# Attention probabilities turned by VectorE blocks and DMAs, with scores two pairs ahead

## The edit

The scores stay in PSUM, and the exponentials are written over them there. VectorE turns them in blocks of 32 x 32 from PSUM into blkT (four instructions a pair); 16 DMAs a pair, from SBUF to SBUF on SyncE's queue, place the blocks in blkP. ScalarE copies blkP into the high part and GpSimd subtracts for the low part; probsT has two buffers, blkT and blkP one each. Scores of a pair are computed two steps ahead instead of one. The chunks of scores are 384, 384, 384 and 449 columns instead of 400, 400, 400 and 401. The splitting of the next context on GpSimd is cut into parts and spread over the steps of a batch. In the last batch some weight transposes come earlier.

```diff
-    CW = (SL - 1) // NC
+    CW = 3 * P
-    SLP = NC * CW + 2
+    SLP = SL + 1
+    Q = P // 32
+    blkT = sb("blkT", [P, Q, NJ, 32], at=xn_at)
-    probs = sb("probs", [P, 2, SL])
-    probsT = sb("probsT", [P, 2, NJ, P], F32R)
+    blkP = sb("blkP", [P, Q, NJ, 32])
+    probsT = sb("probsT", [P, 2, 2, NJ, P], F32R)
...
+            def step(b, t, first, last):                      # SyncE
+                g = b * NT + t
+                sp.wait_ge(blk_ready, g + 1)
+                if not (first and t == 0):
+                    sp.wait_ge(p_ready, g)
+                for a in range(Q):
+                    for c in range(Q):
+                        sp.dma_start(blkP[32 * c:32 * c + 32, a, :, :], blkT[32 * a:32 * a + 32, c, :, :]
+                                     ).then_inc(p_loaded[t % 2], 16)
...
+            def p_low(b, t):                                  # GpSimd
+                pool.wait_ge(p_hi, b * NT + t + 1)
+                pool.tensor_tensor(probsT[:, t % 2, 1, :, :].rearrange("p j (a i) -> p a j i", a=Q), blkP[:],
+                                   probsT[:, t % 2, 0, :, :].rearrange("p j (a i) -> p a j i", a=Q).bitcast(F32),
+                                   ALU.subtract).then_inc(p_ready, 1)
...
-            def t_hi(b, t, i, last):                          # ScalarE
-                act.wait_ge(ring_filled, t_base(b, t, last) + i + 1)
-                act.activation(probsT[0:rows, 0, j0:j1, :].rearrange("p j n -> p (j n)"),
-                               ps[0:rows, ring_bank(i), 0:(j1 - j0) * P], ACT.Copy).then_inc(ring_hi, 1)
+            def p_high(b, t, first):
+                act.wait_ge(p_loaded[t % 2], (b * (NT // 2) + t // 2 + 1) * 16 * Q * Q)
+                if not (first and t < 2):
+                    act.wait_ge(av_filled, b * NT + t - 1)
+                act.activation(probsT[:, t % 2, 0, :, :].rearrange("p j (a i) -> p a j i", a=Q), blkP[:], ACT.Copy
+                               ).then_inc(p_hi, 1)
...
-            def t_lo(b, t, i, last):                          # VectorE
-                dve.wait_ge(ring_hi, t_base(b, t, last) + i + 1)
-                dve.tensor_tensor(probsT[0:rows, 1, j0:j1, :].rearrange("p j n -> p (j n)"),
...
+            def blocks(b, t, g):
+                dve.wait_ge(exp_first, g + 1)
+                if not (isinstance(g, int) and g == 0):
+                    dve.wait_ge(p_loaded[(t + 1) % 2], (b * (NT // 2) + (t + 1) // 2) * 16 * Q * Q)
+                for n in range(NC - 1):
+                    dve.transpose(blkT[:, :, 3 * n:3 * n + 3, :].rearrange("p c j i -> p j c i"),
+                                  ps[:, SC + n, 0:CW].rearrange("p (j c k) -> p j c k", c=Q, k=32))
+                dve.wait_ge(exp_done, g + 1)
+                dve.transpose(blkT[:, :, JA:NJ, :].rearrange("p c j i -> p j c i"),
+                              ps[:, SC + NC - 1, :].rearrange("p (j c k) -> p j c k", c=Q, k=32)).then_inc(blk_ready, 1)
...
-            def probs_transposes(b, t, i, last):              # TensorE
-                pe.wait_ge(ring_freed, t_base(b, t, last) + i - 1)
...
-                pe.wait_ge(exp_done, g + 1)
...
+                if more:
+                    pe.wait_ge(blk_ready, g + 2)
+                    pe.wait_ge(qp_ready, g + 3)
+                    for n in range(NC):
...
                         scores_chunk(n)
...
+                        if n == 1 + spread and before:
+                            o_transposes(g - 1)
+                    if before:
+                        by_wv(pt, g - 1)
...
                 pe.wait_ge(ctx_ready, b + 1)
+                pe.wait_ge(p_ready, g + 1)
                 for j in range(NJ):
```

More of the change, by code:

```diff
@@ L46, in perceiver_layer @@
     SCALE = float(DH) ** -0.5
-    assert NC * CW + 1 == SL and CW % 2 == 0 and SQ == DH and 0 < JR < P and NT == 8
-    GROUPS = [(0, 4), (4, 8), (8, 12), (12, NJ)]
+    assert CL < SL < CL + 512 and SLP % 2 == 0 and SQ == DH and 0 < JR < P and NT == 8 and NJ - JA == Q
     CTG = [(0, 2), (2, 4), (4, 6), (6, 8), (8, 10), (10, 11), (11, 12), (12, NJ)]
-    NG, NCT = len(GROUPS), len(CTG)
-    RING = NT * NG + NCT
-    CT_STEP = NT - 2
+    NCT = len(CTG)
+    CT_STEP = NT - 3
     CT_AT = (0, 1, 5, 8, 11)
     CT_EARLY = len(CT_AT)
-    CT_NEED = [next(i for i, c in enumerate(CTG) if c[1] * P >= min((n + 1) * CW + 2 * (n == NC - 1), JF * P + 1)) + 1
+    CT_NEED = [next(i for i, c in enumerate(CTG) if c[1] * P >= (n + 1) * CW or c[1] == NJ) + 1 if n < NC - 1 else NCT
                for n in range(NC)]
@@ L86, in perceiver_layer @@
     rowsum = sb("rowsum", [P, 2])
-    rinv = sb("rinv", [P, 2])
+    rinv = sb("rinv", [P, 4])
     warm = sb("warm", [P, 8])
@@ L94, in perceiver_layer @@
     xnT = sb("xnT", [P, 2, KD, TOK], F32R)
+    blkT = sb("blkT", [P, Q, NJ, 32], at=xn_at)
+    tail_at = place[0] - 4 * KD * TOK
+    o_lo = sb("o_lo", [P, D], at=tail_at)
+    o_sb = sb("o_sb", [P, D], at=tail_at + 4 * D)
+    oT = sb("oT", [P, KD, P], at=tail_at + 8 * D)
+    bo_row = sb("bo_row", [P, D], at=tail_at + 12 * D)
     heads_at = place[0]
@@ L147, in perceiver_layer @@
     sg, gs, hf = (sb(name, [P, 2, HT], at=gate_at + 8 * n * HT) for n, name in enumerate(("sg", "gs", "hf")))
-    assert WVs_end - heads_at >= 3 * F4 + 4 * HD and q2_at >= raw_at and q2_at + 8 * W4 <= s1_at + 4 * NJ * 2 * D
+    assert WVs_end - heads_at >= 3 * F4 + 4 * HD and q2_at >= raw_at - 4 * D * 2 and q2_at + 8 * W4 <= s1_at + 4 * NJ * 2 * D
     assert raw_at + 4 * W4 <= s1_at and gate_at + 24 * HT <= q2_at + 8 * W4
@@ L186, in perceiver_layer @@
         ring_filled, ring_hi, ring_freed = sem("ring_filled"), sem("ring_hi"), sem("ring_freed")
-        scores_filled, row_max, neg_max, exp_done, sum_done, rinv_ready = (
-            sem("scores_filled"), sem("row_max"), sem("neg_max"), sem("exp_done"), sem("sum_done"), sem("rinv_ready"))
+        scores_filled, row_max, neg_max, exp_first, exp_done, sum_done, rinv_ready = (
+            sem("scores_filled"), sem("row_max"), sem("neg_max"), sem("exp_first"), sem("exp_done"), sem("sum_done"), sem("rinv_ready"))
+        blk_ready, p_loaded = sem("blk_ready"), [sem(f"p_loaded{n}") for n in range(2)]
+        p_hi, p_ready = sem("p_hi"), sem("p_ready")
         av_filled, olo_ready, o_ready = sem("av_filled"), sem("olo_ready"), sem("o_ready")
@@ L206, in perceiver_layer @@
         WT_N = 16 + 9
+        WT_EARLY = 3
         FFN_N = 2 * NM
@@ L245, in ct_base, with after, acc_bank @@
         def ct_base(b):
-            return 0 if isinstance(b, int) and b == 0 else b * RING - NG
-        def t_base(b, t, last):
-            return NCT + b * RING + t * NG + (NCT if t > CT_STEP and not last else 0)
+            return b * NCT
+        def after(b, t, n):
+            return (b, t + n) if t + n < NT else (b + 1, t + n - NT)
+        def acc_bank(t, last):
+            return TP if last and t == NT - 2 else ACC
         def ring_bank(n):
@@ L294, in _, with load_nat @@
             load_raw(1)
[L295 to L303, removed]
+            def load_nat(n, w):
                 sp.dma_start(nat[n][:], w.rearrange("h p d -> (h p) d").rearrange("(r p) d -> p r d", p=P)
                              ).then_inc(nat_loaded, 16)
+            def step(b, t, first, last):
[7 more added lines that the diff above has]
+                                     ).then_inc(p_loaded[t % 2], 16)
+                if t == 0 and not first and not last:
+                    sp.wait_ge(ring_filled, ct_base(b) + NCT)
+                    sp.wait_ge(ctx_ready, b + 1)
+                    load_raw(b + 1)
+                if last and t == 2:
+                    sp.wait_ge(ring_filled, ct_base(NB - 1) + NCT)
+                    sp.wait_ge(ctx_ready, NB)
+                    sp.wait_ge(av_filled, NT * (NB - 1))
+                    for n, w in ((1, k_w), (2, v_w)):
+                        load_nat(n, w)
+                if last and t == NT - 1:
+                    sp.wait_ge(p_loaded[t % 2], G // 2 * 16 * Q * Q)
+                    load_nat(0, q_w)
+            for b in range(NB):
+                for t in range(NT):
+                    step(b, t, b == 0, b == NB - 1)
             sp.wait_ge(qp_filled, G)
@@ L338, in _ @@
                 pool.memset(qbd[lo:hi, :, :, DH - lo:P - lo], 0.0).then_inc(qbd_zeroed, 1)
[L340 to L365, removed]
+            def split_part(b, par, j0, j1, rows, done):
+                pool.tensor_copy(ctxs[0:rows, par, j0:j1, 0, :], raw[0:rows, j0:j1, :]).then_inc(ctx_hi, 1)
+                pool.wait_ge(ctx_hi, done + 1)
+                return pool.tensor_tensor(ctxs[0:rows, par, j0:j1, 1, :], raw[0:rows, j0:j1, :],
+                                          ctxs[0:rows, par, j0:j1, 0, :].bitcast(F32), ALU.subtract)
@@ new lines, in p_low @@
+            def p_low(b, t):
[3 more added lines that the diff above has]
+                                   ALU.subtract).then_inc(p_ready, 1)
+            pool.wait_ge(raw_loaded, 32)
```

(228 more changed lines are left out.)

21 lines of the change are left out of this document (7 added, 14 removed).

## The program it belongs to

```python
x = x + xattn(layernorm(x), ctx, ctx, ...)       # x (8, 64, 256), ctx (8, 1601, 256)
# xattn:
q = (Q @ WQ).reshape(N, ql, 16, 64)
k = (K @ WK).reshape(N, kl, 16, 64)
v = (V @ WV).reshape(N, kl, 16, 64)
weights = softmax(einsum('nqhk,nlhk->nhql', q, k) / sqrt(64), axis=3)
attn = einsum('nhqk,nkhv->nqhv', weights, v).reshape(N, ql, 1024)
return attn @ WO + bO
```

## Baseline

| | before |
|---|---|
| time, median of 3 runs | 921.04 us (920.98 to 922.81) |
| span of the profiled execution | 918.6 us |
| PE busy | 899.7 us (98%) |
| VectorE busy | 526.5 us (57%) |
| ScalarE busy | 441.3 us (48%) |
| GpSimd busy | 126.3 us (14%) |
| chain that ended last, on PE | 93% |
| of it the probability transposes (L1031) | 10% |
| DMA traffic, mean | 28 GB/s |
| stores of the output, 128 KB each, issue to landing | 1.8 us |

### Profiler output for the unedited kernel

The page is one execution under the profiler, slowest core; times in us unless marked ns, Lnnn a source line. Parts: engine busy times, 40 slices in busy tenths (PEclk is TensorE's granted clock), DMA queues, the critical chain, the costliest instruction groups (busy, mean ns, idle before and its releaser), DMA issues.

```text
span 918.6 us, 16003 instructions
## 1 busy us (share of the span) xinstructions
PE 899.7 (98%) x5978; PEld 842.7 (92%) x5978; DVE 526.5 (57%) x1068; ACT 441.3 (48%) x999; POOL 126.3 (14%) x51
## 2 busy tenths in 40 slices
PE   6999999999999999999999999999999999999988
PEld 5899999999999999999999999999999998888988
DVE  7655555555555555565556555655555555778885
ACT  5544544444444544454445444544454444555552
POOL 6600030002100130004000400040000002380000
PEclk9999999999999999999999999999999999999999
DMA  7100020002000100010002000100004001130000
GB/s 243 74 1 1 1 72 1 1 1 73 0 0 0 71 0 0 0 71 0 0 0 71 0 0 0 39 32 0 0 0 138 1 1 47 58 116 1 2 1 24
DMA packets 14193, 26.17 MB, mean 28 GB/s; under 512 B 2760, under 2 KB 12240, under 8 KB 13136
## 3 DMA queue, kind: packets, MB, share of 16 engines
q1 hardware_dynamic: 11504, 25.18, 7.9%
q10 hardware_dynamic: 2656, 0.53, 0.3%
HBM read 25.18 MB, written 0.52 MB: 28 GB/s over the span
## 4 chain that ended last, share of the span: by engine, by line
PE 93%; DVE 5%; ACT 1%; issue 1%; DMA 0%; DVEq 0%
PE ps L1046 31%; PE ps L1139 21%; PE ps L1141 11%; PE ps L1031 10%; PE ps L966 7%; PE ps L1037 3%; PE ps L1061 3%; PE ps L1021 2%; PE ps L1054 2%; PE ps L1263 1%; PE ps L1341 1%; DVE heads L881 1%; PE ps L1277 1%; DVE xn L657 1%; DVE fp L813 1%
## 5 line engine op out<-in xcount | busy, mean ns | idle before, releaser
L1046 PE MATMUL ps<-ctxT,qp 128*128 128x400 f32 (+1 forms) x1536 | 334.0, 358 | 0.2
L1139 PE MATMUL ps<-ctxs,probsT 128*128 (+2 forms) x832 | 309.5, 409 | 0.0
L1046 PEld LDWEIGHTS ps<-ctxT,qp 128*128 128x128 f32 x1536 | 264.2, 189 | 4.8 <-DVE ctxT L699 1.9
L1141 PE MATMUL ps<-ctxs,probsT 128*128 (+2 forms) x832 | 231.9, 279 | 0.0
L706 DVE TENSOR_TENSOR probsT<-ps,probsT 128x512 fp32r<-128x512 f32 (+1 forms) x256 | 150.2, 588 | 126.6 <-ACT probsT L456 125.5
L1139 PEld LDWEIGHTS ps<-ctxs,probsT 128*128 128x128 f32 (+1 forms) x832 | 156.6, 188 | 29.3
L456 ACT ACTIVATE probsT<-ps 128x512 fp32r<-128x512 f32 (+1 forms) x256 | 132.0, 516 | 86.9 <-PE ps L1031 86.1
L1141 PEld LDWEIGHTS ps<-ctxs,probsT 128*128 128x128 f32 (+1 forms) x832 | 157.3, 189 | 0.0
L1031 PE MATMUL ps<-ident,probs 128*128 128x128 f32 (+1 forms) x832 | 132.8, 273 | 2.2 <-issue 1.2
L1031 PEld LDWEIGHTS ps<-ident,probs 128*128 128x128 f32 (+1 forms) x832 | 102.1, 140 | 11.9 <-issue 1.8
L466 ACT ACTIVATE probs<-ps,negmax 128x1200 f32<-128x1200 f32 x64 | 80.8, 1262 | 61.1 <-DVE negmax L727 61.1
(11 more groups left out here) (101 smaller groups left out, 936.4 us busy)
## 6 DMA issues: line engine op xcount, KB each, us to landing
raw<-in_ctx_dram SPq DMA_DIRECT2D x8, 1536.0 KB
WKs<-in_L_xattn_WK_dram SPq DMA_DIRECT2D x4, 256.0 KB, 5.1
WQs<-in_L_xattn_WQ_dram SPq DMA_DIRECT2D x4, 256.0 KB, 6.1
WVs<-in_L_xattn_WV_dram SPq DMA_DIRECT2D x1, 1024.0 KB, 11.9
nat<-in_L_attn_q_w_dram SPq DMA_DIRECT2D x1, 1024.0 KB, 5.4
nat<-in_L_attn_k_w_dram SPq DMA_DIRECT2D x1, 1024.0 KB, 8.0
nat<-in_L_attn_v_w_dram SPq DMA_DIRECT2D x1, 1024.0 KB, 10.3
WOs<-in_L_xattn_WO_dram SPq DMA_DIRECT2D x1, 1024.0 KB, 5.1
```

Of the source, the lines that this page charges most:

```text
L1046: ins = pe.matmul(ps[:, SC + n, 0:w], qp[:, a, k, :], ctxT[:, c, k, n * CW:n * CW + w], start=(r == 0), stop=(r == len(order) - 1))
L1139: pe.matmul(ps[:, ACC, :], probsT[0:r, 0, j, :], ctxs[0:r, b % 2, j, :, :].rearrange("p a d -> p (a d)"), start=(j == 0), stop=False)
L1141: ins = pe.matmul(ps[:, ACC, 0:D], probsT[0:r, 1, j, :], ctxs[0:r, b % 2, j, 0, :], start=False, stop=(j == NJ - 1))
```

## Expected

The prediction took the loop through single blkP to replace TensorE as bound: 5.4 + 1.8 + 1.75 + 3.7 + 0.3 = 12.95 us, taken as 13.5 against 11.85, times 64 is 106 us more: 1025 us, between 860 and 1110.

## On the chip

The edit cost 41.1% of the run time.

The kernel took 1299.34 us (median of 4 runs, 1298.56 to 1300.17) against 921.01 us before on the same chip: a ratio of 1.411, with a 95% interval of 1.409 to 1.413.

A forecast was written before the change was run, and what follows sets the result against it.

The forecast's parts named there:

- The bound before, and what TensorE saves (1.43 us a pair): Pair loop: TensorE bounds at 11.85 us a pair; without the probability transposes, 1.43 us, it would need about 10.4 us.
- The loop through the one buffer as the new bound: Single blkP: a pair's DMAs wait for GpSimd's read of the pair before; the series sums to 12.95 us, above TensorE's 10.4.
- Copy 1.75 us, subtraction 3.7 us, landing 1.8 us, handovers 0.3 us: Loop through blkP, per pair: ScalarE's copy, GpSimd's subtraction of 1664 columns, last DMA's landing after issue, and four handovers.
- The issue of a DMA at 0.34 us, 5.4 us for 16: SyncE in the blkP loop: busy 0.33 to 0.35 us per DMA whatever its size, so 16 cost 5.4 us a pair.
- The sum: Loop through blkP: terms give 12.95 us, or 15.8 with 0.52 us between DMA starts; 13.5 taken, 106 us more over 64 pairs.
- The way to the other side, DMAs cheap enough and then 829 us: 32-row DMAs issue in 0.15 us or less, loop about 10 us, TensorE stays the bound: 829 us; chance of faster 0.28.

## Review

### Why the prediction was right in direction and wrong in size

The main cause of the 1299.3 us: with one buffer for the turned probabilities, a pair is a series of 16 DMA issues by SyncE, the landing of the last, ScalarE's copy and GpSimd's subtraction, 16.9 us, where TensorE had needed 11.85 us with the transposes in its own stream. A second buffer alone (with another operand of the same shape in one product, to make room) brought 1299 to 1066 us, and 8 DMAs a pair instead of 16 alone (half of the probabilities left out) brought it to 1004 us.

- **The bound before, and what TensorE saves (1.43 us a pair): the transposes are gone, the saving never showed.** TensorE had slack at once: 4.5 us a pair in front of the scores. Where it was nearly the bound again, with a second buffer and 8 DMAs a pair, 9.1 us of its busy time a batch were gone, 1.14 us a pair; why not 1.43 is not shown.
- **The loop through the one buffer as the new bound: right.** SyncE waited 7.2 us a pair for GpSimd's read, and the chain around two pairs of the last batch goes through copy, subtraction, issues and landing alone.
- **Copy 1.75 us, subtraction 3.7 us, landing 1.8 us, handovers 0.3 us: right.** Measured 1.6, 3.73, 1.9 and 0.2.
- **The issue of a DMA at 0.34 us, 5.4 us for 16: this step failed.** It took the time in which SyncE was busy with a load of the context as the price of any DMA. An issue of 32 rows from SBUF to SBUF was busy for 0.59 us (median), and the next began 0.63 us after it; 16 took 10.0 us, and the stage from first issue to release was 11.4 us instead of 7.2. That half of the bytes moved the time only to 1290.6 us, and half of the DMAs to 1004.5, shows that it goes by the count and not by the bytes; with four of the 16 issued by ScalarE the time fell to 1159.2, so it is paid on the issuing engine. The prediction had the start-to-start time of two loads, 0.52 us, in its rows, worked out 15.8 us from it, and then settled near the lower sum, at 13.5, without a reason; with 15.8 the same sum gives about 1174 us. The trace before also had dearer issues: SyncE was busy for 0.47 us (median) with each load of 256 KB of WK.
- **The sum.** 3.4 us more than the 13.5, in 64 pairs, are 218 us. Once a batch a pair took 21.5 to 21.9 us, because ScalarE's copy stood in its queue behind copies of the next context; that is 35 us. The first weighted sum started 18.5 us later. Neither was in the prediction. 1025 us and these three are 1296 us.
- **The way to the other side, DMAs cheap enough and then 829 us: it would hardly have led there either.** With a second buffer and 8 DMAs a pair (half of the DMA work left out) the kernel took 915.1 us: TensorE, freed of 9.1 us a batch, waited 5.4 us a batch, mostly for VectorE's subtraction for the q of the next scores, which stands in VectorE's queue behind the block transposes; and the first weighted sum started 15 us later than before.
- **The clock.** Before, TensorE was granted its full clock in nearly the whole kernel. After, it was granted 0.50, the 1.2 GHz level, in the stretch from 507.7 to 512 us behind an idle time of 4.5 us, and the first 12 score matmuls took 4.21 us there. They took 2.38 us with a second buffer and 8 DMAs a pair, where the idle time was 0.64 us and the batch was granted 1.00. So TensorE was busy for 69.3 us more than before although it had less to do. That this cost no time is argued and not shown: the chain of the pairs doesn't pass through TensorE.

The Trainium skill, on its page "DMA: Bandwidth & Descriptors", section "Issuing engines are not separate DMA queues", says that starting DMAs on several engines saves only the time on the sequencer, "which is usually small relative to the DMA itself". The first half agrees with the 1159.2 us of the run in which ScalarE issued four of the 16. The second doesn't describe this case: a DMA's issue, 0.63 us from start to start, was a third of its 1.9 us to landing, and the sixteen issues were 10.0 of the stage's 11.4 us. The measurement decides.

### What to carry to other kernels

Price a step made of many small DMAs by its count: take the time from one issue to the next on the engine that issues them, from DMAs of the same shape if any run has them, and not the busy time of a large load. Then write down the loop through each single buffer as a sum (fill, read, read, free) and compare it with the period of the engine that is to be relieved; work that is taken off the bounding engine is worth nothing while such a loop is longer. And where results stay in PSUM longer, look for the next loop behind it: the producer of the scores now waits for the engine that reads them out, and for what else stands in that engine's queue.

### What the runs showed of the hardware

- A DMA of 32 rows of 1664 bytes from SBUF to SBUF kept SyncE busy for 0.59 us in the median (0.51 at the least), and 0.59 us with 768 bytes a row as well. A load of 1536 KB in rows of 12 KB took SyncE 0.34 us in the kernel before (0.54 us in the one after, median). Why the smaller one costs more is not shown.
- The DMA engines were far from full while this went on: a mean share of 0.34 at 81 GB/s between 511.5 and 522 us.
- VectorE turned 128 x 384 numbers from PSUM in blocks of 32 x 32 in 0.56 us and 128 x 512 in 0.67 us, 2.2 us a pair; the four subtractions that it did before took 2.35 us, so VectorE gained next to nothing by the change.
